# Layer 0's preparation in a new order: context scaled after its transpose, values with their bias, first x tiles normalised early

## The chip, the cores and the metric

The kernel runs on one core of one Trainium2 chip. A core has TensorE (matrix products and transposes, into PSUM), VectorE, ScalarE, GpSimd, and SyncE, which issues most of the DMAs. Each runs its own instruction stream; they wait for each other on semaphores. The metric is the device time of one execution in microseconds, a median over runs. Lower is better.

## The reference

x has 2 sequences of 2048 tokens of 512 floats; the context has 2 x 154 rows of 512. Layer 0 is a pre-norm cross-attention with 8 heads, followed by a small recurrence and a modulation:

```python
x = _layernorm(builder_state, g1, beta1)
base_n = _layernorm(base_state, g1, beta1)          # the context
x = residual + _mha(x, base_n, W_qkv, b_qkv, W_o, b_o)
xn = _layernorm(x, g2, beta2)
U = (xn @ W_in.T + b_in) @ Bmat                     # then s = silu(s @ A.T) + u, token by token
x = residual + ssm_out                              # ssm_out = states @ Cmat
mod = program_probs.mean(axis=1) @ W_prog.T + b_prog
return x + mod[:, None, :]
```

Layer 1 is a post-norm cross-attention with 16 heads over the same context, with a mask. All is float32.

## The kernel before

The program is a chain of four blocks, each with its own five instruction streams; the next block begins when all five of the block before are through. `prepare_layer0` loads weights and context and brings them into the form that the layer's matmuls want; `run_layer` works through x for layer 0; `scan_and_prepare_layer1` and `run_layer` again follow. Products in the layers use a float32 split into a high and a low part (three matmuls each, lines 187 to 189). The layers' order is a table of due times (`TILE`, `UNIT` and their like, sorted in `places`): each item is a piece of work of one kind, and every engine takes its own kinds in that order.

In `prepare_layer0` the order is the list `jobs`. TensorE runs the jobs in turn, job n into PSUM bank n modulo 8; ScalarE evacuates each bank and counts `drained`; VectorE and GpSimd have streams written by hand. The kinds of job: `ctxT` transposes the normalised context (three groups: 128 rows of each batch, and the remaining 26 rows of both), `wT` transposes one 128-row chunk of W_qkv or W_o (4 chunks for each of keys, values, queries, output), `keys` and `values` are the context's projections, `aa`, `wprogT`, `mean`, `mod` prepare the recurrence and the modulation, `wu` and `ubias` are W_in times Bmat and its bias, and `bo` sends the values' bias through W_o.

The first norm's scale g1 and shift beta1 sit in the weights: for each of the 12 chunks of W_qkv VectorE takes a product sum with beta1 (line 502, which gives a bias) and multiplies the chunk by g1 (line 505); the transpose of the chunk waits for that. The values' bias goes through W_o and is added to b_o:

```python
jobs += [("values", g) for g in range(3)]
jobs += [("aa", 0), ("wprogT", 0), ("mean", 0), ("wu", 0), ("bo", 0), ("ubias", 0), ("mod", 0), ("mod", 1)]
```

At the end ScalarE spreads the remainder values over partitions of v (eight copies, line 459). x is not touched in preparation. `run_layer` loads each tile of 128 tokens (`LD`, line 941), takes its statistics on VectorE and the factors on GpSimd (`LN`), normalises it on GpSimd (`LP`, line 1201), transposes it (`XT`, line 988), splits it (`XH` on ScalarE, line 1066, `XL` on VectorE, line 1129), and the query products `Q` follow. One block is two tiles (256 tokens).

Of the kernel before, what the change touches and what calls it, by code (L numbers as in the profile page):

```python
# [21 lines left out]
P = 128  # L22
# [87 lines left out]
def places(layer):  # L110
# [81 lines left out]
def build(nc, a, y_dram):  # L192
    scratch = nc.dram_tensor("x1_dram", (TOKENS, D), F32, kind="Internal").ap()
    with ExitStack() as ctx:
# [14 lines left out]
        with ExitStack() as c1:  # L209
            with ExitStack() as cr:  # L210
                keep["room"] = cr.enter_context(nc.sbuf_tensor("room", [P, 2, KC * 2 * D], F32, side="right"))
                with ExitStack() as c0:
# [5 lines left out]
                        mod=sb0("mod", [P, BATCH, D], F32),  # L218
                    )
                    with ExitStack() as cp:  # L220
                        prepare_layer0(nc, cp, sem, a, keep, l0)
# [118 lines left out]
def prepare_layer0(nc, ctx, sem, a, keep, l0):  # L340
# [6 lines left out]
    g1, b1 = sb("g1_row", [P, D], F32), sb("beta1_row", [P, D], F32)  # L347
    wt = sb("wt", [P, 4, KC, D], F32)
    product_out = sb("product_out", [P, D], F32)
    vbo = sb("values_bias_through_wo", [P, D], F32)  # L350
    wb = sb("wb", [P, NQKV], F32)
    bqkv = sb("bqkv_col", [P, NQKV], F32)
    wbias = sb("wbias", [P, NQKV], F32)
    vb_wide = sb("vb_wide", [P, KC, P], F32)
    cx = cxn = sb("cx", [P, 3, D], F32)
# [4 lines left out]
    win, bm = sb("win", [P, KC, D], F32), sb("bm", [P, KC, P], F32)  # L360
# [9 lines left out]
    ctx_in, row_in, small_in, win_in = sem("p_ctx_in"), sem("p_row_in"), sem("p_small_in"), sem("p_win_in")  # L370
# [3 lines left out]
    biases, filled, drained, split = sem("p_biases"), sem("p_filled"), sem("p_drained"), sem("p_split")  # L374
    mean_ready, vb_ready, bqkv_in = sem("p_mean_ready"), sem("p_vb_ready"), sem("p_bqkv_in")
    v_split, k_split = sem("p_v_split"), sem("p_k_split")
# [7 lines left out]
    rows_order = list(range(KC, NQKV)) + list(range(KC))  # L384
    after_row = {r: n + 1 for n, r in enumerate(rows_order)}
    SMALL = 16 * 13
# [4 lines left out]
    def _(sp):  # L391
        sp.wait_ge(padded, 1)
        for b in range(BATCH):
            sp.dma_start(cx[:, b, :], a["ctx"][b, 0:MAIN, :]).then_inc(ctx_in, 16)
            sp.dma_start(cx[GAP * b:GAP * b + REM, 2, :], a["ctx"][b, MAIN:KEYS, :]).then_inc(ctx_in, 16)
        sp.dma_start(g1[:], load_row(a["g1"])).then_inc(row_in, 16)
        sp.dma_start(b1[:], load_row(a["beta1"])).then_inc(row_in, 16)
        wqkv = a["W_qkv"].rearrange("(m r p) n -> m p r n", p=P, r=KC)
        for m in (1, 2, 0):
            sp.dma_start(nat[:, KC * m:KC * m + KC, :], wqkv[m]).then_inc(w_in[m], 16)  # L400
        sp.dma_start(nat[:, NQKV:, :], a["W_o"].rearrange("(r p) n -> p r n", p=P)).then_inc(w_in[3], 16)

    @block.scalar
    def _(act):
        act.dma_start(bqkv[:], a["b_qkv"].rearrange("(c p) -> p c", p=P), allow_slow_non_contiguous=True).then_inc(bqkv_in, 16)
        act.dma_start(g2[:], a["g2"].rearrange("(c p) -> p c", p=P), allow_slow_non_contiguous=True).then_inc(small_in, 16)
        act.dma_start(b2[:], a["beta2"].rearrange("(c p) -> p c", p=P), allow_slow_non_contiguous=True).then_inc(small_in, 16)
        act.dma_start(b_in[:], a["b_in"].rearrange("(c p) -> p c", p=P), allow_slow_non_contiguous=True).then_inc(small_in, 16)
        for e in range(2):
            act.dma_start(a2[:, STATE * e:STATE * (e + 1)], a["A"]).then_inc(small_in, 16)  # L410
            act.dma_start(keep["cc"][STATE * e:STATE * (e + 1), :], a["Cmat"]).then_inc(small_in, 16)
        act.dma_start(pp[:], a["pp"][:, 0:MAIN, :].rearrange("b p n -> p b n")).then_inc(small_in, 16)
        act.dma_start(wp[:], a["W_prog"].rearrange("(c p) n -> p c n", p=P)).then_inc(small_in, 16)
        act.dma_start(bp[:], load_row(a["b_prog"])).then_inc(small_in, 16)
        act.dma_start(l0["bo"][:], load_row(a["b_o"])).then_inc(small_in, 16)
        act.wait_ge(padded, 3)
        act.dma_start(ppr[0:REM, :, :], a["pp"][:, MAIN:KEYS, :].rearrange("b p n -> p b n")).then_inc(small_in, 16)
        act.dma_start(bm[:, :, STATE:P], a["Bmat"].rearrange("(c p) n -> p c n", p=P)).then_inc(small_in, 16)
        act.dma_start(win[:], a["W_in"].rearrange("(c p) n -> p c n", p=P)).then_inc(win_in, 16)
        for n, (kind, i) in enumerate(jobs):  # L420
            act.wait_ge(filled, n + 1)
            x = bank[n % 8]
            if kind == "ctxT":
                last = evacuate_context(nc, x, ct, ct_rest, i)
            elif kind == "wT":
                m, r = divmod(i, KC)
                last = nc.scalar.activation(wt[:, m, :, P * r:P * r + P], x[:].rearrange("p (k c) -> p k c", k=KC), ACT.Copy)
            elif kind == "keys":
                if i == 0:
                    act.wait_ge(biases, 1)  # L430
                    act.wait_ge(zeroed, 2)
                for e in range(2):
                    rows = slice(HD * e, HD * e + HD)
                    last = keys_high(nc, by_batch(x[rows, :]), wbias[rows, KC + i:KC + i + 1], head_keys(l0, i, e, 0, slice(0, BATCH)))
            elif kind == "values":
                act.wait_ge(zeroed, 2)
                if i < BATCH:
                    last = nc.scalar.activation(main_values(l0, i, 0, False), x[:].rearrange("p (u e d) -> p u e d", e=2, d=HD),
                                                ACT.Copy)
                else:  # L440
                    last = nc.scalar.activation(rest[0:2 * GAP, :], x[0:2 * GAP, :], ACT.Copy)
# [6 lines left out]
            elif kind == "wu":  # L448
                last = nc.scalar.activation(wur[:], x[:].rearrange("p (c n) -> p c n", c=KC), ACT.Copy)
# [4 lines left out]
            elif kind == "bo":  # L454
                last = nc.scalar.activation(vbo[:], x[:], ACT.Copy)
            last.then_inc(drained, 1)
        act.wait_ge(v_split, 3)
        for dst, src in scatter_rest(l0, 0, rest):
            nc.scalar.activation(dst, src, ACT.Copy)

    @block.gpsimd
    def _(pool):
        nc.gpsimd.memset(cx[0:2 * GAP, 2, :], 0.0).then_inc(padded, 1)
        nc.gpsimd.memset(bm[:], 0.0).then_inc(padded, 1)
        nc.gpsimd.memset(ppr[:], 0.0).then_inc(padded, 1)
# [6 lines left out]
        nc.gpsimd.memset(l0["kbd"][:].bitcast(F32), 0.0).then_inc(zeroed, 1)  # L472
        nc.gpsimd.memset(l0["v"][:].bitcast(F32), 0.0).then_inc(zeroed, 1)
# [804 lines left out]
```

## Time and profile before

| what | value |
|---|---|
| median of 3 runs | 1290.81 us (1289.27 to 1291.46) |
| profiled execution, its own time | 1288.69 us |
| its span, first to last instruction | 1286.9 us |
| TensorE busy | 1226.9 us (95%) |
| VectorE, ScalarE, GpSimd busy | 881.2, 733.7, 752.8 us (68%, 57%, 58%) |
| preparation of layer 0 ends, next block begins | 65.69 us |
| first transpose, first query matmul of layer 0 | 72.92 us, 77.64 us |

The profile is of one execution; its time is 1.8 us longer than its span, since a run also has a little around the first and the last instruction. PE stands for TensorE's matmuls, PEld for its weight loads, DVE for VectorE, ACT for ScalarE, POOL for GpSimd, SP for SyncE; L502 is line 502 of the kernel. A float32 matmul shows as two records.
### The profile page before, as it was taken

To read this page: it belongs to the slowest core of one execution; us is meant where nothing else is said; L and a number is where in the kernel's file an instruction comes from. 1 tells how busy PE (TensorE), PEld (TensorE's weight loads), DVE (VectorE), ACT (ScalarE), POOL (GpSimd) and SP (SyncE) were. 2 spreads that over 40 slices of the span, in tenths; PEclk is the share of its full clock that TensorE was granted. 3 is DMA by queue.
4 is the path that set the end of the run, shared out by engine and by line. 5 is a ranking of instruction groups with operands and counts; after the bars stand their busy time and mean duration, and the time that the engine had idled before them with its cause. 6 is when DMAs were issued, how large, how long until landed. Compare 5 with 4: busy or idle time off the path is not lost.

```text
span 1286.9 us, 27618 instructions
## 1 busy us (share of the span) xinstructions
PE 1226.9 (95%) x8331; PEld 1093.2 (85%) x8331; DVE 881.2 (68%) x2882; ACT 733.7 (57%) x2528; POOL 752.8 (58%) x1435
## 2 busy tenths in 40 slices
PE   5869999999999969989999999999999999999996
PEld 3559999999999954369999999999999999999995
DVE  6547777877877733767766777676677677767764
ACT  2437666666666624246665655665666566656662
POOL 5047887887787752034546645664665566466556
PEclk9979999999999989989999999999999999999999
DMA  8033212212212112420001101101100010011000
GB/s 235 1 109 140 84 52 73 75 51 75 75 50 66 50 50 98 103 66 2 9 26 34 32 5 33 34 10 50 50 34 10 26 34 10 26 34 34 10 9 34
DMA packets 44160, 64.32 MB, mean 50 GB/s; under 512 B 14213, under 2 KB 16517, under 8 KB 44013
## 3 DMA queue, kind: packets, MB, share of 16 engines
q1 hardware_dynamic: 38348, 60.32, 15.2%
q10 hardware_dynamic: 5665, 2.22, 0.7%
q8 instruction: 70, 1.15, 0.4%
q14 instruction: 77, 0.63, 0.2%
HBM read 44.49 MB, written 18.04 MB: 49 GB/s over the span
## 4 chain that ended last, share of the span: by engine, by line
PE 56%; POOL 0%; DVE 0%; ACT 0%; POOLq 0%; issue 0%; DVEq 0%
PE bank L187 15%; PE bank L189 15%; PE bank L188 14%; PE bank L1024 7%; PE bank L995 2%; PE bank L1035 1%; PE bank L1034 1%; PE bank L988 1%; DVE ring_l L1172 0%; POOLq L237 0%; ACT L1097 0%; POOL ring_l L1241 0%; POOL ring_l L1245 0%; ACT probs_l L1097 0%; POOL ring_l L1231 0%
## 5 line engine op out<-in xcount | busy, mean ns | idle before, releaser
L1216 POOL TENSOR_TENSOR normed_l<-probs_l,inv_l 128x256 f32<-128x256 f32 x384 | 235.6, 613 | 354.1 <-DVE inv_l L1156 348.3
L1097 ACT ACTIVATE probs_l<-bank,least_l 128x154 f32<-128x154 f32 x768 | 291.2, 390 | 6.6 <-DVE least_l L1144 3.3
L1080 ACT ACTIVATE probsT_high_l<-bank 128x384 fp32r<-128x384 f32 x384 | 189.2, 493 | 145.3 <-PE bank L1024 144.3
L1160 DVE TENSOR_TENSOR probsT_low_l<-bank,probsT_high_l 128x384 fp32r<-128x384 f32 x384 | 211.1, 550 | 45.5 <-ACT probsT_high_l L1080 44.4
L187 PE MATMUL bank<-xT_high_l,wq_high 128*128 128x256 f32 x768 | 233.4, 304 | 3.7 <-DVE xT_low_l L1129 3.7
L189 PE MATMUL bank<-xT_high_l,wq_low 128*128 128x256 f32 x768 | 218.1, 284 | 0.0
L188 PE MATMUL bank<-xT_low_l,wq_high 128*128 128x256 f32 x768 | 217.8, 284 | 0.0
L1149 DVE CUSTOM_DVE_ANT_0 bank<-bank,mask 128x154 f32<-128x154 f32 x512 | 152.1, 338 | 66.9 <-PE bank L189 66.9
L1024 PE MATMUL bank<-ident,normed_l 128*128 128x128 f32 x1152 | 187.9, 272 | 0.0
L187 PE MATMUL bank<-wo_high,catT_high_l 128*128 128x512 f32 x384 | 161.3, 420 | 2.5 <-DVE ring_l L1172 2.5
L1024 PEld LDWEIGHTS bank<-ident,normed_l 128*128 128x128 f32 x1152 | 144.7, 141 | 20.4
L1097 ACT ACTIVATION_READ_ACCUMULATOR probs_l<-bank,least_l 128x1 f32 x768 | 159.5, 208 | 0.0
L1087 ACT ACTIVATE catT_high_l<-bank 128x256 fp32r<-128x256 f32 x192 | 74.1, 386 | 144.2 <-PE bank L1035 124.8
L187 PEld LDWEIGHTS bank<-xT_high_l,wq_high 128*128 128x128 f32 x768 | 147.5, 192 | 10.2 <-issue 6.5
L188 PEld LDWEIGHTS bank<-xT_low_l,wq_high 128*128 128x128 f32 x768 | 147.6, 192 | 5.5 <-issue 3.6
L189 PE MATMUL bank<-wo_high,catT_low_l 128*128 128x512 f32 x384 | 151.3, 394 | 0.0
L188 PE MATMUL bank<-wo_low,catT_high_l 128*128 128x512 f32 x384 | 151.2, 394 | 0.0
L189 PEld LDWEIGHTS bank<-xT_high_l,wq_low 128*128 128x128 f32 x768 | 147.2, 192 | 0.0
L1075 ACT ACTIVATE qT_high_l<-bank,nbq 128x256 fp32r<-128x256 f32 x192 | 91.0, 474 | 85.6 <-PE bank L189 85.5
L1220 POOL TENSOR_TENSOR normed_l<-probs_l,inv_l 128x104 f32<-128x104 f32 x384 | 138.4, 360 | 0.0
L187 PE MATMUL bank<-kbd,qT_high_l 128*128 128x308 f32 x384 | 136.5, 355 | 1.3 <-ACT probs_l L1097 1.3
L1137 DVE TENSOR_TENSOR catT_low_l<-bank,catT_high_l 128x256 fp32r<-128x256 f32 x192 | 80.2, 418 | 61.0 <-ACT catT_high_l L1087 60.4
(195 smaller groups left out, 2949.2 us busy)
## 6 DMA issues: line engine op xcount, KB each, us to landing
fresh_l<-in_x_dram SPq DMA_DIRECT2D x32, 256.0 KB, 2.7
ring_l<-in_x_dram SPq DMA_DIRECT2D x32, 256.0 KB, 3.0
x_dram<-out_l SPq DMA_DIRECT2D x32, 256.0 KB, 2.1
ring_l<-x_dram SPq DMA_DIRECT2D x32, 256.0 KB, 2.7
y_dram<-ring_l SPq DMA_DIRECT2D x32, 256.0 KB, 2.0
room<-in_W_qkv_dram SPq DMA_DIRECT2D x3, 1024.0 KB, 13.4
room<-in_Wk_dram SPq DMA_DIRECT2D x1, 2048.0 KB, 8.0
room<-in_Wv_dram SPq DMA_DIRECT2D x1, 2048.0 KB, 7.8
```

What stands on the lines that cost most here:

```text
L187: nc.tensor.matmul(out, sh, mh, start=start, stop=False)
L188: nc.tensor.matmul(out, sh, ml, start=False, stop=False)
L189: return nc.tensor.matmul(out, sl, mh, start=False, stop=stop)
L1024: last = nc.tensor.transpose(PT[it.nth % 2][:, P * c:P * c + P], normed[:, side, P * c:P * c + P], ident[:])
L1075: nc.scalar.activation(qt[0][:, n % QUERIES, :], bank_of["Q", n, 0][:, 0:BLOCK], ACT.Identity, bias=l["nbq"][:, u:u + 1]).then_inc(s["q_hi ...
L1080: nc.scalar.activation(pt[0][:, n % 2, :, P * j:P * j + P], by_chunk(PT[it.nth % 2], 3), ACT.Copy).then_inc(s["pt_high"], 1)
L1097: last = nc.scalar.activation(probs[:, it.nth % PROBS, SECOND * h:SECOND * h + KEYS], S[it.nth % 2][:, KEYS * h:KEYS * h + KEYS], ACT.Exp, ...
L1137: nc.vector.tensor_tensor(low, bank_of["PV", n, 0][:, 0:BLOCK], high.bitcast(F32), ALU.subtract).then_inc(s["O_split"], 1)
L1149: last = nc.vector.tensor_tensor_reduce(out=cols, in0=cols, in1=l["mask"][:, batch_of(block_of(n)), :], scale=1.0, scalar=NO_KEY, op0=ALU. ...
L1160: nc.vector.tensor_tensor(low, by_chunk(PT[it.nth % 2], 3), high.bitcast(F32), ALU.subtract).then_inc(s["pt_split"], 1)
L1216: nc.gpsimd.tensor_tensor(y[:, 0:2 * P].rearrange("p (h k) -> p h k", h=2), mains, by.unsqueeze(2).to_broadcast([P, 2, MAIN]), ALU.mult)
L1220: nc.gpsimd.tensor_tensor(twice, rest.unsqueeze(1).to_broadcast([P, 2, 2, REM]), by.unsqueeze(1).unsqueeze(3).to_broadcast([P, 2, 2, REM]) ...
```

## The change

The first norm's scale and shift are applied to the context after its transpose, where they are one number per partition: four ScalarE activations for the first context group, four VectorE instructions each for the other two. The weights of keys and values go to TensorE as they are loaded; those of the queries are still scaled on VectorE, four chunks instead of twelve. The values get their bias when VectorE takes them out of PSUM, into the context's tile, from which they are split; ScalarE no longer evacuates them, and the product of the bias with W_o is gone. The scatter of the remainder values goes from ScalarE to GpSimd. The first two tiles of x are loaded and normalised in preparation, and their `LD`, `LN`, `LP` are left out of the layer's table. Jobs, loads and memsets get a new order, W_in is loaded into the room of the keys' weights once the keys are done, and most small loads go from ScalarE's queue to SyncE's.

The core of the diff:

```diff
@@ places @@
-                add(at + offs[j], kind, n, j)
+                if layer or n or kind not in ("LD", "LN", "LP"):
+                    add(at + offs[j], kind, n, j)
@@ prepare_layer0 @@
-    jobs = [("ctxT", g) for g in range(3)] + [("wT", r) for r in range(KC, 2 * KC)] + [("keys", u) for u in range(KC)]
+    jobs = [("aa", 0), ("wprogT", 0), ("mean", 0)]
+    jobs += [("ctxT", g) for g in range(3)] + [("wT", r) for r in range(KC, 2 * KC)] + [("keys", u) for u in range(KC)]
+    jobs += [("mod", 0), ("mod", 1)]
     jobs += [("wT", r) for r in list(range(2 * KC, NQKV)) + list(range(KC)) + list(range(NQKV, NQKV + KC))]
-    jobs += [("values", g) for g in range(3)]
-    jobs += [("aa", 0), ("wprogT", 0), ("mean", 0), ("wu", 0), ("bo", 0), ("ubias", 0), ("mod", 0), ("mod", 1)]
+    jobs += [("values", g) for g in (2, 0, 1)] + [("wu", 0), ("ubias", 0)]
...
+    by_dve = [("ctxT", 1), ("ctxT", 2)] + [("values", g) for g in range(3)]
...
     @block.sync
+        sp.dma_start(nat[:, KC:2 * KC, :], wqkv[1]).then_inc(w_in[1], 16)
         sp.dma_start(g1[:], load_row(a["g1"])).then_inc(row_in, 16)
         sp.dma_start(b1[:], load_row(a["beta1"])).then_inc(row_in, 16)
...
+        for j in range(TILES):
+            sp.dma_start(fresh[:, j, :], x_tile(j)).then_inc(x_in, 16)
+        sp.wait_ge(padded, 3)
...
+        sp.wait_ge(filled, after_job["keys", KC - 1])
+        sp.dma_start(win, a["W_in"].rearrange("(c p) n -> p c n", p=P)).then_inc(win_in, 16)
...
     @block.scalar
+        act.dma_start(g1c[:], column(a["g1"]), allow_slow_non_contiguous=True).then_inc(col_in, 16)
+        act.dma_start(b1c[:], column(a["beta1"]), allow_slow_non_contiguous=True).then_inc(col_in, 16)
+        act.dma_start(bqk[:], column(a["b_qkv"][0:2 * D]), allow_slow_non_contiguous=True).then_inc(col_in, 16)
...
             if kind == "ctxT":
-                last = evacuate_context(nc, x, ct, ct_rest, i)
+                act.wait_ge(col_in, 16 * 3)
+                for k in range(KC):
+                    last = with_affine(ct[:, k, 0:MAIN], x[:, P * k:P * k + P], k)
...
     @block.vector
+        dve.wait_ge(col_in, 16 * 3)
+        for g in (1, 2):
+            x = job_bank("ctxT", g)
+            dve.wait_ge(filled, after_job["ctxT", g])
+            for k in range(KC):
+                if g < BATCH:
+                    last = with_affine(ct[:, k, SECOND:SECOND + MAIN], x[:, P * k:P * k + P], k)
...
+        for g in (2, 0, 1):
+            w = MAIN if g < BATCH else 2 * GAP
+            dve.wait_ge(filled, after_job["values", g])
+            full = cx[0:w, g, :]
+            step.then(nc.vector.tensor_tensor(full, job_bank("values", g)[0:w, :], bv[0:w, :], ALU.add))
+            dve.sem_inc(v_kept, 1)
+            if g < BATCH:
+                high, low = (main_values(l0, g, 0, part) for part in (False, True))
+                step.then(nc.vector.tensor_copy(high, whole(full)))
+                nc.vector.tensor_tensor(low, whole(full), high.bitcast(F32), ALU.subtract)
...
     @block.tensor
-                if i < NQKV:
-                    pe.wait_ge(scaled, after_row[i])
+                if i < KC:
+                    pe.wait_ge(scaled, i + 1)
                 else:
-                    pe.wait_ge(w_in[3], 16)
+                    pe.wait_ge(w_in[i // KC], 16)
@@ run_layer @@
-                pe.wait_ge(s["tile_normed" if layer == 0 else "SS_drained"], it.nth + 1)
+                if layer == 0:
+                    after(pe, s["tile_normed"], it.nth + 1 - TILES)
+                else:
+                    pe.wait_ge(s["SS_drained"], it.nth + 1)
```

In GpSimd's stream of the preparation, around the context's normalisation, before the change (cx is the context, kbd and v hold layer 0's keys and values, hu the recurrence's states):

```order
L472 MEMSET kbd 128x4928
L473 MEMSET v 128x4096
L475 TENSOR_TENSOR ctx_rstd<-ctx_mv,ctx_minus_half 128x3
L477 TENSOR_TENSOR ctx_shift<-ctx_mv,ctx_rstd 128x3
L481 TENSOR_SCALAR cx<-cx,ctx_rstd,ctx_shift 128x512 x2
L481 TENSOR_SCALAR cx<-cx,ctx_rstd,ctx_shift 64x512
L484 MEMSET hu 64x4128
L486 MEMSET hu 64x32
```

and with it:

```order
L493 TENSOR_TENSOR ctx_shift<-ctx_mv,ctx_rstd 128x3
L497 TENSOR_SCALAR cx<-cx,ctx_rstd,ctx_shift 128x512 x2
L497 TENSOR_SCALAR cx<-cx,ctx_rstd,ctx_shift 64x512
L500 MEMSET kbd 128x4928
L501 MEMSET bm 128x512
L502 MEMSET v 128x4096
L503 MEMSET hu 64x4128
L505 MEMSET hu 64x32
L508 TENSOR_TENSOR x_rstd<-x_mv,ctx_minus_half 128x2
L510 TENSOR_TENSOR x_shift<-x_mv,x_rstd 128x2
L513 TENSOR_SCALAR fresh<-fresh,x_rstd,x_shift 128x512 x2
L518 COPY v<-values_rest 26x4x64 x8
```

The memsets of kbd, bm and v have moved from ahead of the context's normalisation to behind it; the normalisation of two x tiles (fresh) and the eight scatter copies have come in at the end.

TensorE's jobs of the preparation behind the keys, before (room holds the loaded weights, wt the transposed ones, cnT the transposed context):

```order
L578 MATMUL bank<-cnT,wt 128x320 x16
L573 MATMUL bank<-ident,room 128x128 x48
L585 MATMUL bank<-wt,cnT 128x512 x8
L585 MATMUL bank<-wt,cnT_rest 64x512 x4
L589 MATMUL bank<-ident,a 128x64
L592 MATMUL bank<-ident,wprog 64x128 x4
L595 MATMUL bank<-ones,pp 64x1
L596 MATMUL bank<-ones,pp_rem 64x1
L595 MATMUL bank<-ones,pp 64x1
L596 MATMUL bank<-ones,pp_rem 64x1
L601 MATMUL bank<-bm,win 128x128 x16
L614 MATMUL bank<-wt,vb_wide 128x512 x4
```

and after:

```order
L638 MATMUL bank<-cnT,wt 128x320 x16
L671 MATMUL bank<-wprogT,mean_wide 128x512 x2
L632 MATMUL bank<-ident,room 128x128 x48
L645 MATMUL bank<-wt,cnT_rest 64x512 x4
L645 MATMUL bank<-wt,cnT 128x512 x8
L662 MATMUL bank<-bm,wt 128x128 x16
L667 MATMUL bank<-b_in_col,bm 128x1
L668 MATMUL bank<-beta_col,wu_raw 128x1
```

The modulation (wprogT) has moved ahead of the twelve weight chunks, the small jobs on a, wprog and pp to the program's start, out of this piece, and the product with vb_wide, the bias through W_o, is gone.

VectorE at the seam between preparation and layer 0, from the last weight split to the first queries, before (normed_l and ln_constants_l are the layer's own tiles, xT_low_l the low half of the transposed x):

```order
L549 TENSOR_TENSOR bo<-bo,values_bias_through_wo 128x512
L552 TENSOR_TENSOR mod<-mod,bprog_row 128x512 x2
L220 UNCONDITIONAL_BRANCH
L1103 UNCONDITIONAL_BRANCH
L1105 MEMSET normed_l 128x1152
L1107 MEMSET ln_constants_l 128x1 x4
L1111 BN_STATS stats_l<-fresh_l 128x6
L1113 BN_AGGR mv_l<-stats_l 128x2
L1111 BN_STATS stats_l<-fresh_l 128x6
L1113 BN_AGGR mv_l<-stats_l 128x2
L1129 TENSOR_TENSOR xT_low_l<-bank,xT_high_l 128x4x128 x2
```

and after:

```order
L327 CAST wu_high<-wu_scaled 128x512
L333 TENSOR_TENSOR wu_low<-wu_scaled,wu_high 128x512
L222 UNCONDITIONAL_BRANCH
L1163 UNCONDITIONAL_BRANCH
L1165 MEMSET normed_l 128x1152
L1167 MEMSET ln_constants_l 128x1 x4
L1189 TENSOR_TENSOR xT_low_l<-bank,xT_high_l 128x4x128 x2
L1171 BN_STATS stats_l<-fresh 128x6
L1173 BN_AGGR mv_l<-stats_l 128x2
L1224 SCALAR_TENSOR_TENSOR qT_low_l<-bank,nbq,qT_high_l 128x256 x2
```

The statistics of the first two tiles have left the seam; what comes before the first query's low half (qT_low_l) is the next tile's statistics, as before.

## Rows read from the trace of the kernel before

**Rows 1.** Timeline of 60:100; columns: start, us, engine, line, operation, idle before

```profile
62.05 3.39 ACT L459 ACTIVATE v<-values_rest 26x256 fp32r<-26x256 f32 x8
...
65.69 0.52 POOL L1181 MEMSET cx<- 64x512 f32 x1 [47.92 <-POOLq L220]
...
66.01 1.02 DVE L1105 MEMSET normed_l<- 128x1152 f32 x1 [3.26 <-PEq L220]
...
69.56 0.69 DVE L1111 BATCH_NORM_STATS2 stats_l<-fresh_l 128x6 f32<-128x512 f32 x1 [2.50 <-DMA fresh_l<-in_x_dram]
...
72.92 1.12 PE L988 MATMUL bank<-ident,fresh_l 128*128 128x128 f32 x4 [11.52 <-POOL fresh_l L1201]
...
74.70 0.69 DVE L1129 TENSOR_TENSOR xT_low_l<-bank,xT_high_l 128x512 fp32r<-128x512 f32 x1 [3.43 <-ACT xT_high_l L1066]
...
77.64 0.58 PE L187 MATMUL bank<-xT_high_l,wq_high 128*128 128x256 f32 x1 [1.41 <-DVE xT_low_l L1129]
```

**Rows 2.** Timeline of the first 25 us, the same columns

```profile
3.08 0.60 ACTq L410 DMA_DIRECT2D a<-in_A_dram  x1
...
6.80 3.51 POOL L473 MEMSET v<- 128x4096 f32 x1
...
9.28 1.06 DVE L497 TENSOR_SCALAR ctx_mv<-ctx_mv 128x3 f32<-128x3 f32 x1
...
11.70 2.26 POOL L481 TENSOR_SCALAR cx<-cx,ctx_rstd,ctx_shift 128x512 f32<-128x512 f32 x3
...
12.61 2.56 PE L317 MATMUL bank<-ident,cx 128*128 128x128 f32 x12 [12.61 <-POOL cx L481]
...
14.66 0.69 DVE L502 CUSTOM_DVE_ANT_0 product_out<-room,beta_row 128x512 f32<-128x512 f32 x1 [4.32 <-DMA room<-in_W_qkv_dram]
...
21.95 3.57 PE L578 MATMUL bank<-cnT,wt 128*128 128x320 f32 x6 [0.69 <-ACT wt L427]
```

**Rows 3.** Timeline of 25:60, the same columns

```profile
30.46 1.04 ACT L263 ACTIVATE kbd<-bank,wbias 64x308 fp32r<-64x308 f32 x2 [1.11 <-PE bank L578]
...
37.76 1.23 DVE L327 TENSOR_SCALAR wq_high<-wt 128x2048 fp32r<-128x2048 f32 x1 [1.40 <-ACT wt L427]
...
49.21 0.27 PE L589 MATMUL bank<-ident,a 64*128 64x64 f32 x1
...
50.53 3.84 PE L601 MATMUL bank<-bm,win 128*128 128x128 f32 x32
...
55.03 1.26 DVE L545 TENSOR_SCALAR wu_scaled<-wu_raw,g_col 128x128 f32<-128x128 f32 x4 [3.73 <-ACT wu_raw L449]
...
56.79 0.69 DVE L331 TENSOR_TENSOR wu_low<-wu_scaled,wu_high 128x512 fp32r<-128x512 f32 x1
...
57.64 0.28 PE L606 MATMUL bank<-b_in_col,bm 128*128 128x1 f32 x2
...
59.52 0.17 ACT L451 ACTIVATE ubias<-bank 128x1 f32<-128x1 f32 x1 [1.08 <-PE bank L607]
```

**Rows 4.** Groups by line, 0:66; busy us and mean ns, then idle before

```profile
L578 PE MATMUL bank<-cnT,wt 128*128 128x320 f32 x32 | 10.6, 498 | 0.7 <-ACT wt L427 0.7
...
L610 PE MATMUL bank<-wprogT,mean_wide 64*128 64x512 f32 x4 | 2.0, 615 | 0.0
...
L511 DVE TENSOR_SCALAR nbq<-wbias 128x4 f32<-128x4 f32 x1 | 0.2, 169 | 0.0
```

**Rows 5.** Timeline of 478:490, TensorE alone

```profile
482.77 2.56 PE L317 MATMUL bank<-ident,cx 128*128 128x128 f32 x12 [0.82 <-PEq L224]
```

**Rows 6.** Windows of 1 us; PE, PEld, DVE, ACT, POOL busy, PEclk, DMA share, GB/s

```profile
83.00:84.00 1.00, 1.00 (x8) 1.00 (x8) 0.32 (x1) 0.48 (x1) 0.00 (x0) 0.73 0.00 0
...
486.00:487.00 1.00, 1.00 (x4) 0.54 (x4) 0.00 (x0) 0.09 (x1) 1.00 (x1) 0.85 1.03 414
```

**Rows 7.** DMA issues of 0:70; KB each, median us from issue to landing

```profile
win<-in_W_in_dram ACTq DMA_DIRECT2D x1, 1024.0 KB, 17.2
...
bqkv_col<-in_b_qkv_dram ACTq DMA_DIRECT2D x1, 6.0 KB, 3.0
```

More of the change, by code:

```diff
@@ L413, in _ @@
[L413 to L418, printed above, removed]
@@ L498, in _, with with_affine @@
         nc.vector.tensor_scalar(mv[:, :, 1], mv[:, :, 1], EPS, None, ALU.add).then_inc(ctx_stats, 1)
+        def with_affine(dst, src, k):
+            return nc.vector.tensor_scalar(dst, src, g1c[:, k:k + 1], b1c[:, k:k + 1], ALU.mult, ALU.add)
+        dve.wait_ge(drained, drains["mean", 0])
+        dve.wait_ge(consts, 2)
+        for b in range(BATCH):
+            nc.vector.tensor_scalar(mean_wide[:, b, :], ones[0:64, :], mean[:, b:b + 1], None,
+                                    ALU.mult).then_inc(mean_ready, 1)
@@ L512, in _ @@
-        dve.wait_ge(consts, 2)
-        dve.wait_ge(biases, 2)
-        for k in range(KC):
-            nc.vector.tensor_scalar(vb_wide[:, k, :], ones[:], wbias[:, 2 * KC + k:2 * KC + k + 1], None,
-                                    ALU.mult).then_inc(vb_ready, 1)
         for i in range(KC):
-            x = bank[(after_job["keys", i] - 1) % 8]
-            dve.wait_ge(drained, after_job["keys", i])
+            x = job_bank("keys", i)
+            dve.wait_ge(drained, drains["keys", i])
             for e in range(2):
@@ L522, in _ @@
                 high, low = (head_keys(l0, i, e, part, slice(0, BATCH)) for part in range(2))
-                ins = keys_low(nc, by_batch(x[rows, :]), wbias[rows, KC + i:KC + i + 1], low, high)
+                ins = keys_low(nc, by_batch(x[rows, :]), bqk[rows, KC + i:KC + i + 1], low, high)
             ins.then_inc(k_split, 1)
+        step.then(nc.vector.tensor_tensor(wbias[:], bqk[:, 0:KC], wb[:], ALU.add))
+        nc.vector.tensor_scalar(l0["nbq"][:], wbias[:], -SCALE, None, ALU.mult)
+        dve.wait_ge(small_in, SMALL)
@@ L539, in _ @@
-        dve.wait_ge(drained, after_job["mean", 0])
-        for b in range(BATCH):
-            nc.vector.tensor_scalar(mean_wide[:, b, :], ones[0:64, :], mean[:, b:b + 1], None,
-                                    ALU.mult).then_inc(mean_ready, 1)
-        dve.wait_ge(drained, after_job["wu", 0])
+        for j in range(TILES):
+            dve.wait_ge(x_in, 16 * TILES)
+            step.then(nc.vector.bn_stats(x_stats[:, j, :], fresh[:, j, :]))
+            step.then(nc.vector.bn_aggr(x_mv[:, j, :], x_stats[:, j, :]))
@@ L550, in _ @@
-        for b in range(BATCH):
-            dve.wait_ge(drained, after_job["mod", b])
-            nc.vector.tensor_tensor(l0["mod"][:, b, :], l0["mod"][:, b, :], bp[:], ALU.add)
     @block.tensor
@@ L557, in _ @@
         for n, (kind, i) in enumerate(jobs):
-            after(pe, drained, n - 7)
-            if n >= 8 and jobs[n - 8][0] == "values":
-                pe.wait_ge(v_split, jobs[n - 8][1] + 1)
-            if n >= 8 and jobs[n - 8][0] == "keys":
-                pe.wait_ge(k_split, jobs[n - 8][1] + 1)
+            if n >= 8:
+                was, j = jobs[n - 8]
+                if was == "values":
+                    pe.wait_ge(v_kept, n - 8 - FIRST_VALUES + 1)
+                elif jobs[n - 8] not in by_dve:
+                    pe.wait_ge(drained, drains[jobs[n - 8]])
+                if was == "keys":
+                    pe.wait_ge(k_split, j + 1)
+                if was == "ctxT" and j:
+                    pe.wait_ge(c_kept, j)
             x = bank[n % 8]
@@ L610, in _ @@
                 last = nc.tensor.matmul(x[:], mean_wide[:, i, :], wpt[:], start=True, stop=True)
-            elif kind == "bo":
-                pe.wait_ge(vb_ready, KC)
-                for k in range(KC):
-                    last = nc.tensor.matmul(x[:], vb_wide[:, k, :], wt[:, 3, k, :], start=(k == 0), stop=(k == KC - 1))
             last.then_inc(filled, 1)
```

187 lines of the change are left out of this document (105 added, 82 removed).

## The prediction

> **What bounds the kernel now.** I read the page's busy shares first: TensorE 95%, no other engine above 68%. The two layers' steady state is TensorE's, and the change doesn't touch what happens in it. The page's 40 slices then show where TensorE is not busy: the first three, those around the end of layer 0, and one at layer 1's start. The change acts in the first three alone, so the question is by how much the first query matmul of layer 0 moves; what follows it hangs on nothing outside the kernel and moves with it.
>
> That matmul starts at 77.64 us. The timeline back from it [rows 1]: ScalarE scatters the value remainders (8 copies, 3.39 us) until 65.44, with TensorE long done; the next block begins at 65.69; the first x tile is asked for there and reaches VectorE at 69.56; statistics, GpSimd's normalisation, transposes at 72.92 and the evacuations lead to 77.64. From the block's start to the first query matmul pass 11.95 us. Of the preparation I read two more pieces. At its start [rows 2] the keys' weights are there at 14.66, every chunk of them is multiplied by the scale on VectorE before TensorE may transpose it, and the keys' matmuls begin at 21.95. At its end [rows 3] TensorE goes from the values (done 49.21) through small jobs, the U weights (50.53), the bias through W_o, the U bias (57.64 to 59.52) and the modulation.
>
> **The change, part by part.**
>
> *To the keys' first matmul.* VectorE ends the context's statistics with tiny instructions on 128x3 elements. The first takes 1.06 us and ends at 10.34, just behind GpSimd's memset of v, which ends at 10.31 [rows 2]; its like takes 169 ns with GpSimd idle [rows 4]. So a GpSimd instruction can hold VectorE until it ends. The change puts that memset behind the context's normalisation.
>
> The Trainium skill (SBUF — State Buffer, "Who interferes with whom") has this as an exclusive lock: a GpSimd instruction and a VectorE cast, copy or tensor_scalar that uses both ports wait for each other's whole length. The trace agrees (1.06 against 0.17). The rule also speaks against this change, which puts a scatter and a normalisation on GpSimd beside new casts on VectorE. By it every one of those casts could wait for a whole GpSimd instruction, and the time would be up to 1.7 more than the sum below; with no such waits it would be 0.5 less.
>
> GpSimd's normalisation so starts at 11.70 - 0.85 = 10.85, the context's transposes at 11.76 (0.91 behind it and 2.56 long, as now), and they end at 14.3. The keys' weights need VectorE no more and are asked for ahead of two 256 KB rows; even landing at 14.66 they would cost 0.4. Sixteen transposes at 1.12 us a four (the half-clock row of [rows 1]) end at 18.8; from the last transpose to the keys pass 0.69 [rows 2]: 19.45, 2.5 earlier. The affine evacuations (four on ScalarE, eight on VectorE; a quarter to a third of a microsecond each, as the scaling of the U weights, 1.26 for four) end beside these transposes. The three program jobs put first run while TensorE has nothing else. The memset of kbd, moved behind the normalisation, has 1.2 times the elements of v's 3.51 us and ends by 17.5, before the first key is evacuated.
>
> *Keys to values.* From 21.95 to 49.21 are 27.26 us. The modulation joins them: 2.0 [rows 4]. Against that stands the clock. The keys take 10.6 us for 32 records; late in them ScalarE evacuates a group in 1.04 after 1.11 of waiting for it [rows 3], 2.15 a group and 8.6 for all four. So the first run at half clock (1.2 GHz), and before them TensorE had done spaced transposes. In the changed order transposes run without a gap from 11.76 to 18.8. Elsewhere twelve gapless transposes begin at 482.77 [rows 5], and within the microsecond 486 the granted clock is back at full [rows 6]. By the first case nothing changes, by the second the keys run at 2.4 GHz from their start, 2.0 less. I take the second, as the nearer: 27.26 + 2.0 - 2.0, values done at 46.7. The twelve later weight transposes stay paced by ScalarE's evacuations, as now.
>
> *Tail.* From the U matmuls' start at 50.53 to the end of the scaled weights' last half (56.79 + 0.69) are 6.95 us. This chain stays and starts right at 46.7: 53.65. The U bias, whose wait for the U weights' evacuation lay behind the bias product, now shows that wait, but ends sooner: 55.03 - 50.53 + 1.88 + 0.17 = 6.55. W_in, now asked for when the keys are done (28), would be there by 45.3 even at its present 17.2 us [rows 7]. Gone from the path are the small jobs (1.3), the bias product, the modulation behind it, and the scatter.
>
> *What could be later than the tail.* VectorE: the query weights' split starts at 37.76 now, 15.81 behind the keys, so at 35.26. Both splits take at most 8.0 (1.23 for a high half [rows 3], four times 0.69 for a low one), x's statistics 1.8, three groups of values at most 2.1 each (three instructions up to 0.69): 51.4. The scaling can start at 46.7 + 4.5 = 51.2. So there is no room, and I charge 0.5 for waits on GpSimd (bounds 0 and 2.2, three casts behind a GpSimd instruction of 0.75). GpSimd: x's normalisation goes from 45.1 to 48.0 (1.36 as between 10.34 and 11.70, then 0.75 a tile), then come the eight copies. A GpSimd copy of 26x256 is not in the trace; ScalarE's took 0.42, a GpSimd instruction with twice the elements 0.75 [rows 1, 2]. With 0.07 of wait each, they end between 51.9 and 54.6; I take the middle: hidden (upper end 0.4). Block end 54.15, next block 0.25 later as now: 54.4, 11.3 earlier.
>
> *Start of layer 0.* Load, statistics and normalisation of the first tiles are gone. Left are TensorE's entry (0.4; VectorE enters 0.32 after the block began), 1.12 of transposes, 0.66 to the first subtract and 0.69 for it; the second tile's transposes follow at once, so its subtract ends 4.05 after the start [rows 1]. VectorE's memsets (1.02 and four small ones) end before the first subtract. 11.95 - 4.05 = 7.9, at half clock. The next tile's statistics now stand behind a load that is asked for with the first transposes, and ahead of the first query's low half on VectorE. It lands some 3.9 later (69.56 less the block's start), 5.5 after the start; the low half has its data only after 6.5. Free.
>
> *Sum.* 11.3 + 7.9 = 19.2. The profiled execution took 1288.69 us (span 1286.9): 1269.5. It lies 2.1 under the runs' median of 1290.81, and the forecast is for such runs: 1271.6.
>
> **Rivals.**
>
> The clock stays low through the keys, for which the kernel's own start speaks. The 2.0 is then not given: 1273.6.
>
> The clock is up from the context's transposes on and stays up over the seam. The keys' weights then go at ScalarE's pace, 0.6 a chunk (2.0 less), the layer's transposes give 0.9, and the query matmuls, which now run from 77.64 into the microsecond 83 at half clock [rows 6], 5.6 us, give 2.8: 1271.6 - 5.7 = 1265.9. Against it: TensorE's last dense work ends 4 us before the layer's first transposes, which now, after a pause, run at half clock.
>
> The small loads come late. The context's evacuation now waits for three columns of 2 to 4 KB, issued behind five loads on ScalarE's queue while a megabyte streams on the other; TensorE and both evacuating engines stand behind it. A 6 KB column took 3.0 us from its issue, the slowest load of that queue 17.2 [rows 7]. Eight issues of 0.60 [rows 2] end at 5.7, so they land between 8.7 and 22.9; they are wanted at 12.7. The nearer row is the column's: nothing. At the other end the keys begin at 25: 5.5 lost, 1277.1.
>
> Slower than before: GpSimd's scatter. It holds the block's end and so everything behind it. It begins at 48.0 and stays hidden up to 0.77 us a copy; every 0.1 beyond costs 0.8. From (54.15 + 19.2 - 48.0)/8 = 3.2 us a copy on the whole gain is eaten, over four times the dearer row; 4 us a copy end at 80.0 and give 1297.5. These copies go from one set of partitions to another, which no GpSimd row here does; nothing else speaks for it.
>
> The layer's start doesn't shrink, because the first transposes are released by something that the trace hides behind the normalised tile. Then 1279.5. Against it: the other waits of this instruction are for banks that have been free for microseconds.
>
> **Chances.** Forecast 0.50, low clock 0.20, high clock 0.14, late columns 0.10, no shorter start 0.03, slow scatter 0.03. The range, 1266 to 1278, takes in the first four; the last two lie outside. Two tenths of a percent, 2.6 us, is about what a measurement of this kernel can tell from no change: faster 0.95, within it 0.02, slower 0.03.
>
> **What will show it.** In the changed profile: the context's tiny VectorE instructions at about 0.17 us; the keys' weights transposed without gaps; keys from about 19.5, 0.27 us a record; values done near 46.7; the block's end near 54, with VectorE's U split last; the first query matmul at 58.5, and from there the same distances as before. The forecast is wrong if the layers' own length changes by more than 2 us, if the context's evacuation waits for its columns, or if GpSimd's copies end the preparation.

## The result

The changed kernel takes 1277.12 us (1276.76 to 1279.03, 4 runs); the kernel before took 1291.13 beside it (1289.27 to 1291.8, 4 runs). Ratio 0.9906, 95% interval 0.9890 to 0.9921: faster by 14.0 us where 19.2 were forecast. The profiled execution took 1277.37 (span 1275.6).

The timeline of the changed kernel, from several stretches (columns as in [rows 1]; one line stands for a group of like instructions):

```profile
10.43 0.17 DVE L530 TENSOR_SCALAR ctx_mv<-ctx_mv 128x3 f32<-128x3 f32 x1
...
13.14 2.58 PE L319 MATMUL bank<-ident,cx 128*128 128x128 f32 x12
...
15.65 2.52 PE L632 MATMUL bank<-ident,room 128*128 128x128 f32 x16
...
23.89 2.37 DVE L534 TENSOR_SCALAR cnT<-bank,g_col,beta_col 128x128 f32<-128x128 f32 x8 [9.45 <-DMA bqk_col<-in_b_qkv_dram]
23.95 1.50 ACT L446 ACTIVATE cnT<-bank,beta_col,g_col 128x128 f32<-128x128 f32 x4 [10.54 <-DMA bqk_col<-in_b_qkv_dram]
25.34 2.07 ACT L459 ACTIVATE wt<-bank 128x512 f32<-128x512 f32 x4
...
27.50 10.32 PE L638 MATMUL bank<-cnT,wt 128*128 128x320 f32 x32 [9.33 <-ACT wt L459]
...
55.61 3.73 PE L662 MATMUL bank<-bm,wt 128*128 128x128 f32 x32
...
56.91 4.62 POOL L518 CAST v<-values_rest 26x256 fp32r<-26x256 f32 x8
...
60.27 1.66 DVE L605 TENSOR_SCALAR wu_scaled<-wu_raw,g_col 128x128 f32<-128x128 f32 x4
...
63.40 0.52 POOL L1241 MEMSET cx<- 64x512 f32 x1 [1.88 <-POOLq L222]
...
63.44 1.06 PE L1045 MATMUL bank<-ident,fresh 128*128 128x128 f32 x8 [1.41 <-PEq L222]
...
66.08 0.58 PE L188 MATMUL bank<-xT_high_l,wq_high 128*128 128x256 f32 x1 [1.57 <-DVE xT_low_l L1189]
```

The tiny context instruction takes 0.17 where it took 1.06 [rows 2], and the keys' weights go through TensorE in 2.52 us without a gap. Then TensorE stands still for 9.33 us. The last of the three columns lands at 23.9; ScalarE and VectorE stand idle before it from 13.4 and 14.4; ScalarE then still has its affine part (1.50) and the four weight evacuations queued behind it (2.07). The keys start at 27.50, later than before (21.95, [rows 2]). From the block's end to the first query matmul pass 2.68 us instead of 11.95 [rows 1].

The DMA queues and issues of 0:70 of the changed kernel (q1 is SyncE's queue, q10 ScalarE's; for issues KB each and median us to landing):

```profile
q1 hardware_dynamic: 6574, 8.63, 40.0%
q10 hardware_dynamic: 3121, 0.25, 3.4%
...
room<-in_W_qkv_dram SPq DMA_DIRECT2D x3, 1024.0 KB, 12.7
...
g_col<-in_g_dram ACTq DMA_DIRECT2D x1, 2.0 KB, 11.1
beta_col<-in_beta_dram ACTq DMA_DIRECT2D x1, 2.0 KB, 13.6
bqk_col<-in_b_qkv_dram ACTq DMA_DIRECT2D x1, 4.0 KB, 18.6
```

The forecast had gone by the 6 KB column that took 3.0 [rows 7]; these took 11.1, 13.6 and 18.6. In 14:22 of the same trace, while they land beside the weights, the two queues pass (queue, packets, MB, share of 16 engines):

```profile
q1 hardware_dynamic: 1441, 2.84, 98.2%
q10 hardware_dynamic: 1417, 0.01, 11.3%
```

The windows of the changed kernel (columns as in [rows 6]) show the clock:

```profile
16.00:18.00 2.00, 2.00 (x16) 1.93 (x14) 0.00 (x0) 0.00 (x0) 2.00 (x1) 1.00 1.10 351
...
20.00:22.00 2.00, 0.00 (x0) 0.00 (x0) 0.00 (x0) 0.00 (x0) 2.00 (x1) 0.56 1.09 346
...
28.00:30.00 2.00, 2.00 (x5) 1.24 (x4) 1.93 (x6) 0.00 (x0) 0.00 (x0) 0.50 0.69 202
...
70.00:71.00 1.00, 1.00 (x7) 1.00 (x6) 0.04 (x1) 0.00 (x0) 0.69 (x1) 0.50 0.00 0
71.00:72.00 1.00, 1.00 (x8) 1.00 (x8) 0.00 (x0) 0.39 (x1) 0.00 (x0) 0.78 0.00 0
```

It rises to 2.4 GHz under the keys' weights: the first six of their sixteen transposes start 0.21 us or more apart, the last ten, from 16.9 on, 0.11. It falls to 1.2 GHz in the wait, and the keys begin at half clock; the query matmuls run at half clock into the microsecond 71, as before they did into 83 [rows 6]. The layers have not changed: from the first query matmul to the span's end are 1209.5 us, 1209.3 before.

### The profile page after: what moved, and what is told of

Same layout as the page of the kernel before. It is cut to its first block, busy times and chain, and to the rows that moved or that the text cites. A ratio compares the mean times of both kernels' runs of the same rounds, so it can differ in the third digit from the quotient of the medians.

```text
span 1275.6 us, 27587 instructions
## 1 busy us (share of the span) xinstructions
PE 1219.0 (96%) x8323; PEld 1088.9 (85%) x8323; DVE 875.9 (69%) x2868; ACT 727.4 (57%) x2515; POOL 756.2 (59%) x1437
## 4 chain that ended last, share of the span: by engine, by line
PE 56%; POOL 0%; DVE 0%; ACT 0%; DMA 0%; POOLq 0%; issue 0%
PE bank L188 15%; PE bank L190 15%; PE bank L189 15%; PE bank L1084 7%; PE bank L1052 2%; PE bank L1095 1%; PE bank L1094 1%; PE bank L1045 1%; DMA ring_l<-x_dram 0%; DVE ring_l L1232 0%; DVE xT_low_l L1189 0%; POOLq L239 0%; ACT L1157 0%; POOL ring_l L1301 0%; POOL ring_l L1305 0%
```

## The experiments

All are edits of the changed kernel. Runs 1 to 4 shared ten runs of the kernel before (median 1290.4), 5 to 8 seven (1289.1), the last nine (1289.0). The intervals of runs 1, 2, 4, 5 and 8 overlap, so what separates these five is read from their traces and not from their times.

**1. Columns first on ScalarE's queue.**

```diff
+        act.dma_start(g1c[:], column(a["g1"]), ...).then_inc(col_in, 16)     # and b1c, bqk
         for e in range(2):
             act.dma_start(a2[:, STATE * e:STATE * (e + 1)], a["A"]).then_inc(prog_in, 16)
```

> The three column loads go first on ScalarE's queue, ahead of the five program loads; nothing else is changed. Theory (turns): in the changed kernel the columns land at 15.0, 18.0 and 23.9 us because each of their 2048 four-byte elements takes a turn on the DMA engines against a 2 KB piece of the weights' stream. Issued before that stream they land by 8 us, the keys start near 20 instead of 27.5, and the time is 1270 (1268 to 1272). Rival (own length): 2048 four-byte elements take some 19 us whatever runs beside them. Then they land near 20, the keys start near 24, and the time is 1273 to 1275.

1273.02 us, ratio 0.9881 (0.9852 to 0.9909). The columns landed 2.3 to 4.5 us after their issue and nothing waited for them, so they are not slow by their own length; the time falls into the rival's range all the same, for another reason. Now the program loads were behind. The timeline of this run:

```profile
15.96 0.34 PE L649 MATMUL bank<-ident,a 64*128 64x64 f32 x1 [15.96 <-DMA pp_rem<-in_pp_dram]
...
18.14 3.52 POOL L502 MEMSET v<- 128x4096 f32 x1
18.17 2.59 PE L319 MATMUL bank<-ident,cx 128*128 128x128 f32 x12
...
18.47 3.33 DVE L539 TENSOR_SCALAR mean_wide<-ones,mean 64x128 f32<-64x128 f32 x2 [8.62 <-ACT mean L471]
...
24.52 8.85 PE L638 MATMUL bank<-cnT,wt 128*128 128x320 f32 x32 [0.79 <-ACT wt L459]
```

The three small jobs stand first in TensorE's order, so pp_rem (13 KB) holds the context's transposes until 18.17. The program loads are pieces of 256 bytes, and in 12:14 of this trace ScalarE's queue passes 325 packets beside 322 of SyncE's: they too go one for one. A load's place in the queue decides, as the theory had it, but moving one load only passes the wait to the next.

**2. SyncE asks for the values', queries' and output weights only when the columns have landed.**

```diff
+        sp.wait_ge(col_in, 16 * 3)
         sp.dma_start(nat[:, 2 * KC:NQKV, :], wqkv[2]).then_inc(w_in[2], 16)
```

> The columns keep their late place, but SyncE asks for the weights of values, queries and output only when the columns have landed. Theory (turns): with the keys' weights and two rows (1.5 MB) alone beside them the columns land by 13 to 14, the keys start near 18 to 19, the later weights still come in time, 1269 to 1271. Rival (own length): they land at 22 to 24 as before, the held weights come 10 us later than now, and the time is 1277 to 1282.

1269.96 us (1268.03 to 1278.38), ratio 0.9864 (0.9828 to 0.9900). The timeline of this run:

```profile
13.42 1.50 ACT L447 ACTIVATE cnT<-bank,beta_col,g_col 128x128 f32<-128x128 f32 x4 [0.89 <-PE bank L319]
...
19.19 8.85 PE L639 MATMUL bank<-cnT,wt 128*128 128x320 f32 x32 [0.73 <-ACT wt L460]
...
45.83 3.73 PE L663 MATMUL bank<-bm,wt 128*128 128x128 f32 x32
...
53.63 0.52 POOL L1242 MEMSET cx<- 64x512 f32 x1 [1.88 <-POOLq L222]
...
57.02 0.58 PE L188 MATMUL bank<-xT_high_l,wq_high 128*128 128x256 f32 x1 [1.41 <-DVE xT_low_l L1190]
```

The loads are the same, and so is their order on their queue; only the weights behind them start later. In 11:12, where SyncE's loads run out (columns as in the packets above):

```profile
q10 hardware_dynamic: 1662, 0.01, 93.0%
q1 hardware_dynamic: 26, 0.03, 9.3%
```

Nothing waits for a column any more: without the weights ScalarE's queue passes in one microsecond more packets than in the eight of 14:22 beside them. This is the kernel that the forecast described: keys at 19.19 (forecast 19.45) and at full clock from their start (8.85 for 32 against 10.6, [rows 4]), next block at 53.6 (54.4), queries at 57.02 (58.45).

**3. x tiles loaded and normalised in the layer again**, as in the kernel before.

```diff
-                if layer or n or kind not in ("LD", "LN", "LP"):
-                    add(at + offs[j], kind, n, j)
+                add(at + offs[j], kind, n, j)
```

> The changed kernel with the first two x tiles loaded and normalised in the layer again, as before; all else as changed. If the gain at the layer's start is what the two traces show (block start to first query matmul 11.95 before, 2.68 changed), the time rises by 8.5 to 9 us, to about 1286; half a microsecond may come back since GpSimd's and VectorE's work on x leaves the end of the preparation. Rival: the tiles' 512 KB in the early stream are part of what makes the columns late; then the preparation ends 1 us or more earlier and the time rises by under 8, to 1284 or less.

1285.77 us (7 runs), ratio 0.9967 (0.9955 to 0.9978): 8.65 more than the changed kernel. In its trace the first transposes begin at 70.00 and the queries at 74.72, 10.8 behind the block's start at 63.91. By the two ratios to the kernel before it is 7.9. So some 8 to 8.65 of the 14.0 us come from this part. The rival is out: the last column landed at 23.5 instead of 23.9, and the preparation ended 0.5 later, not earlier.

**4. Columns as sixteen rows of 512 bytes, turned by one transpose on TensorE.**

```diff
+        act.dma_start(vec[KC * i:..., :], row.rearrange("(c p) -> c p", p=P)).then_inc(col_in, 16)
...
+                last = nc.tensor.transpose(x[:, 0:4 * KC], vec[:], ident[0:4 * KC, 0:4 * KC])
```

> The three columns are loaded as 16 rows of 512 B and turned into columns by one transpose on TensorE and one copy on ScalarE. Theory (turns): what counts is the number of pieces, 16 instead of 2048; the columns are there by 6 us, the context's evacuation waits for nothing, the keys start at 18.5 to 19.5 and at full clock, 1266 to 1269. Rival: any small load that shares the engines with the weights' stream comes late whatever its number of pieces; then the keys start after 22 and the time is 1272 or more.

1272.49 us, ratio 0.9860 (0.9843 to 0.9876). The rows are transposed at 4.47 and the columns evacuated from 6.17, but pp_rem again came late, at 14.73, and the keys at 23.89: the rival's start and time. The edit changes two things, rows and first place in the queue. Run 1 had first place alone; its columns were there at 6.3 and its time is the same within the intervals, so what the rows alone are worth was not run.

**5. Run 4 with the small jobs behind the transposes of the keys' weights.**

```diff
-    jobs = [("cols", 0), ("aa", 0), ("wprogT", 0), ("mean", 0)]
+    jobs = [("cols", 0)]
...
+    jobs += [("aa", 0), ("wprogT", 0), ("mean", 0)] + [("keys", u) for u in range(KC)]
```

> The columns come as rows with one transpose, as in the run before (1272.5 us), where the three small jobs on a, wprog and pp, first in TensorE's order, waited for the last program load until 14.73 and held the context's transposes to 16.96. Here these jobs stand behind the transposes of the keys' weights, and VectorE's mean_wide behind the copy of the remainder. Theory (the start is set by whichever small load is late and stands first in an engine's order): the context's transposes begin when it is normalised, near 12.0, keys near 18.8, 5 us earlier, and the time is 1267.5. Rival (the weights or the late part of the preparation set the time by now, VectorE above all, for which the forecast saw no room): keys still early, but the values or the U split do not move with them, and the time stays at 1270 to 1272.5.

1269.76 us (1266.39 to 1273.58), ratio 0.9842 (0.9824 to 0.9860). Keys at 19.19, near the theory's 18.8; the rest of the gain did not come, as the rival said. VectorE's timeline beside GpSimd's in this run:

```profile
18.25 3.52 POOL L504 MEMSET v<- 128x4096 f32 x1
...
19.49 5.89 DVE L555 TENSOR_SCALAR mean_wide<-ones,mean 64x128 f32<-64x128 f32 x2 [1.64 <-ACT mean L473]
...
21.71 3.53 POOL L505 MEMSET hu<- 64x4128 f32 x1
...
30.64 4.45 DVE L270 SCALAR_TENSOR_TENSOR kbd<-bank,vec_cols,kbd 64x308 fp32r<-64x308 f32 x8
```

Two instructions that take 0.47 alone (run 9) took 5.89, to the end of GpSimd's two memsets. The low keys behind them ended at 35.1, and the weight transposes, which wait for the keys' banks, spread from 29.91 to 38.4.

**6. TensorE kept busy at the seam**: eight transposes behind the U bias, nine ahead of the first query matmul, into unread banks.

```diff
+                if layer == 0 and n == 0:
+                    for c in range(9):
+                        nc.tensor.transpose(bank[:, P * (c % 2):P * (c % 2) + P], ident[:], ident[:])
                 pe.wait_ge(s["x_split"], TILES * (block_of(n) + 1))
```

> The changed kernel with idle TensorE filled at the seam: eight transposes behind the U bias and nine more between the first tiles' transposes and the first query matmul, into banks that nothing reads. In the changed kernel the granted clock fell to 0.50 at about 65 and the query matmuls ran at half clock from 66.08 into the microsecond 71. Theory (the clock falls because TensorE pauses): the clock stays at 1.00 over the seam, the query matmuls have 0.12 us a record instead of 0.21 from their start, and the time is 2.5 less, 1274.6. Rival (what the query matmuls save is waited for at once, since ScalarE's softmax of the first block sets the pace behind them): the clock stays up but the time changes by less than 1 us. Second rival (clock falls all the same): the added transposes cost 0 to 1.5, 1277 to 1278.6.

1278.14 us, ratio 0.9912 (0.9896 to 0.9929). The time is the second rival's. The clock fell under the eight added transposes and was back at 65.8, ahead of the nine:

```profile
62.26 1.85 PE L671 MATMUL bank<-ident,room 128*128 128x128 f32 x8
...
67.57 0.38 PE L188 MATMUL bank<-xT_high_l,wq_high 128*128 128x256 f32 x1 [0.43 <-DVE xT_low_l L1195]
67.79 0.28 PE L189 MATMUL bank<-xT_low_l,wq_high 128*128 128x256 f32 x1
```

so the block ended 1.0 later and the queries came 1.5 later (0.36 of both was there before the seam, the U matmuls beginning at 55.97 instead of 55.61), but at full clock; from them to the context's transposes of layer 1 are 402.68 us instead of 405.13. So the half-clock queries cost 2.45 us that nothing in layer 0 gives back; 0.96 of it is left at the end of that layer. The time shows none of it: from there to the first query matmul of layer 1 are 78.61 us here and 76.94 in the changed kernel, a stretch that the edit doesn't touch and that takes 75.2 to 78.6 us in the traces of this case.

**7. No scatter of the remainder values.**

```diff
-        for n, (dst, src) in enumerate(scatter_rest(l0, 0, rest)):
-            nc.gpsimd.tensor_copy(dst, src).then_inc(pool_step, 1)
```

> The changed kernel without the eight GpSimd copies of the value remainders; this part of the values is left out of the computation. In the changed kernel they take 4.62 us beside VectorE's last value casts and the scaling of the U weights, which took 1.66 for four instead of 1.26. Theory (the copies are hidden but hold VectorE now and then): the scaling is back at 1.26 to 1.35, the block ends 0.4 to 0.6 earlier, and the time is 1276.6. Rival (GpSimd's copies cost nothing, the scaling is long for another reason): no change at 1277.1 and 1.66 again. Second rival (the copies end the preparation): 2 us or more less.

1277.71 us, ratio 0.9915 (0.9899 to 0.9932). The scaling of the U weights took 1.24 instead of 1.66, and from the U matmuls' start to the next block are 7.15 us instead of 7.79: GpSimd's copies are hidden but hold VectorE for 0.64. The time shows nothing of it, since here the layer's first transposes fell to half clock (1.94 for eight instead of 1.06) and the queries began at 66.29.

**8. Run 4 with the later weights held until the program loads are there.**

```diff
+        sp.wait_ge(prog_in, 16 * 5)
         sp.dma_start(nat[:, 2 * KC:NQKV, :], wqkv[2]).then_inc(w_in[2], 16)
```

> The columns come as rows with one transpose, the order of the jobs is the changed kernel's, and SyncE asks for the values', queries' and output weights only when the five program loads have landed. Theory (small loads are late because the weights' stream on the other queue takes turns with them): the program loads land by 9, the small jobs are over when the context is normalised, keys start near 18.9 and the time is 1267.5, as with the jobs moved. Rival (the program loads are slow by themselves, or the weights are now late): pp_rem still lands behind 12, or the transposes of the values' weights wait for their load, and the time stays at 1270 or above.

1270.44 us, ratio 0.9855 (0.9839 to 0.9872). The rival's value: pp_rem still came at 12.79, with only the context, the keys' weights and two rows beside it, and the keys at 21.85. The later weights were worth 1.9 us of its landing (14.73 without the hold). The rest is in part the same turns: in 5:13 of this trace ScalarE's queue passes 902 packets for 0.22 MB beside 872 of SyncE's. Why only 29 of the 902 fall into 6:8 is open.

**9. Run 5 with VectorE's two held instructions behind the scaling of the queries' weights**, and transposes at the seam: five ahead of the U bias, six behind it, nine ahead of the queries.

```diff
             nc.vector.tensor_tensor(nat[:, r, :], nat[:, r, :], g1[:], ALU.mult).then_inc(scaled, 1)
+        nc.vector.tensor_copy(ct_rest[:]..., rests)
+        dve.wait_ge(drained, drains["mean", 0])                               # and mean_wide
```

> The run with the columns by transpose and the three small jobs behind the transposes of the keys' weights (1269.8 us, keys from 19.19, values begun at 38.37 against 35.28 in the run that holds the weights), with VectorE's copy of the remainder and its mean_wide moved behind the scaling of the queries' weights, and the same added transposes at the seam. In the run before mean_wide took 5.89 us for two instructions while GpSimd's memsets of v and hu ran (18.25 to 25.24), so VectorE's low keys ended at 35.1 and four transposes of weights waited for their banks. Theory (the memsets held these two instructions, and through them the banks): the scaling runs at once from 16.5, the low keys follow ScalarE's high ones, the 48 transposes run in 5.5, values begin near 35.3, and with the seam at full clock the time is 1266 to 1267. Rival (the casts and low keys themselves are slow beside GpSimd, or the scaling is held as well): low keys still end behind 33, values begin behind 37, and the time is 1268 or more.

1265.88 us (1265.05 to 1268.19, 5 runs), ratio 0.9817 (0.9798 to 0.9836): the lowest median of all; the changed kernel's ratio is 0.9906. Its timeline:

```profile
17.92 8.88 PE L640 MATMUL bank<-cnT,wt 128*128 128x320 f32 x32
...
25.71 0.47 DVE L561 TENSOR_SCALAR mean_wide<-ones,mean 64x128 f32<-64x128 f32 x2
...
28.64 5.46 PE L634 MATMUL bank<-ident,room 128*128 128x128 f32 x48
...
55.54 0.56 PE L188 MATMUL bank<-xT_high_l,wq_high 128*128 128x256 f32 x1
```

The banks are free, the 48 transposes take 5.46, values begin at 34.03. At the seam the theory was half right: the clock fell to half at 53 all the same and the nine transposes took 2.13, ending 0.2 behind the data of the queries, but it was back in the microsecond 56, and to the end of layer 0 are 403.04 us instead of the 405.18 of run 5. Of the 6.45 us by which layer 0 ends earlier than in run 5, 4.31 lie ahead of the queries (1.27 already ahead of the keys, where the context's transposes began 0.34 earlier and those of the keys' weights took 2.50 instead of 3.43), 2.14 behind their start. The medians of the two kernels are only 3.9 apart: the traced execution is the slowest of run 5 and the fastest of run 9.

The same transposes in the kernel of run 2 were expected to give 1267.3, or 1269 to 1270.5 if the clock fell during the U bias all the same. It fell in the microsecond 52, behind the U bias, and the time was 1269.1 against 1270.0, ratio 0.9842 (0.9821 to 0.9863): no gain clear of the spread. In that trace the distance from the first query matmul to the context's transposes of layer 1 did shrink, to 402.84 from 405.07, but the queries began 1.0 later and the untouched stretch behind took 78.32 instead of 75.31.

## Why the prediction was wrong

By its own steps, in profiled executions. One of its own signs of being wrong came: the context's evacuation waited for its columns.

- *To the keys' first matmul* failed. The tiny instructions (0.17), the gapless weight transposes and ScalarE's lag were as forecast; "The nearer row is the column's: nothing" was not. The keys began at 27.50 instead of 19.45: 8.05 lost. The forecast took the landing from a column that was issued first on its queue, ahead of the weights' stream, and its sum charged nothing for the megabyte on the other queue. With the stream held back (run 2) the keys begin at 19.19, so the rest of the step was right to 0.3 in sum (the context's transposes 0.5 later than forecast, those of the keys' weights shorter).
- Why it was so long: the last column's 1024 elements land over 5.9 us (18.0 to 23.9, issue plus landing of the last two), 64 on each of 16 engines if they are spread evenly, 92 ns each. In 18:24 the engines move 341 GB/s, 21.3 each: 2 KB in 96 ns. So each 4-byte element waited for one 2 KB piece of a weight row. The packets show it: 1417 on ScalarE's queue beside 1441 on SyncE's in 14:22, one for one, and 1662 in one microsecond where the weights are held back. The Trainium skill (DMA: Bandwidth & Descriptors, "Queues, rings and completion order") has an engine taking turns between queues by packet, with some 9 to 17 descriptors in one. The turns agree. The number does not: in each tenth of a microsecond of 16:17 there start 16 to 20 elements and 16 to 19 weight pieces, about one of each per engine, and no bursts.
- The rival of the late columns was what happened, and its mechanism was right. Its price, 5.5, was too low: the columns landed at 23.9 and not at 22.9, from there to the keys it allowed 2.1 where ScalarE's affine part (1.50) and the weight evacuations queued behind it (2.07) took 3.6, and it left out the clock, which falls in the pause. That its time of 1277.1 was met is luck: the 2.1 us between the profiled execution and the median, carried over, were not there in the changed kernel (1277.37 and 1277.12).
- *Keys to values*: 28.11 to the U matmuls against 27.26, 0.86 over, because of that clock. With the columns early it was 26.64, and the keys ran at full clock from their start: the 2.0 was rightly taken, for a kernel without the pause.
- *Tail*: 7.79 from the U matmuls to the next block, forecast 7.70. Waits on GpSimd, charged at 0.5, were 0.64 (run 7). The scatter took 0.58 a copy, ended at 61.53 and stayed hidden.
- *Start of layer 0*: 2.68 instead of 4.05. About half of that is the clock, which was still up under the first transposes; in run 2, where it was not, it was 3.4. Of the other half 0.36 is TensorE's entry, 0.04 where 0.4 was charged. Removing the part costs 7.9 to 8.65, forecast 7.9.

Together 8.05 + 0.86 + 0.09 - 1.37 = 7.63, and the first query matmul came at 66.08 instead of 58.45.

## What to carry to other kernels

A DMA is priced by what is in flight on all queues when it is issued, not by the duration of its like on an idle queue; a column of single elements beside a weights stream was the worst case here. What helped was to ask for it ahead of the stream (runs 1 and 4) or to hold the stream back (run 2). Sent as rows and transposed it is 16 pieces instead of 2048, which the one-for-one turns speak for, but rows in the late place were not tried. When a load becomes a condition of the first stage, everything queued behind the waiting instruction on its engine is part of the price, and so is the clock that the pause loses. Work that nobody waits for yet (small jobs, a broadcast) doesn't belong ahead of the chain that everybody waits for, and VectorE's copies and scalings don't belong beside long memsets on GpSimd.

## What the runs showed of the hardware

- A VectorE tensor_scalar of 64x128, 0.47 for two alone, took 3.33 beside one GpSimd memset and 5.89 across two; product sums and multiplications beside the same memsets kept their 0.69 (runs 2 and 9). A memset only writes, so a GpSimd instruction need not read to hold VectorE. The Trainium skill (SBUF — State Buffer, "Who interferes with whom") says which engine issues first decides who waits, for the whole instruction; these rows agree.
- With two queues busy, packets went one for one whatever their size: 4 bytes against 2 KB (1417 and 1441 in 14:22 of the changed kernel), 256 bytes against 2 KB (325 and 322 in 12:14 of run 1). Alone, ScalarE's queue passed 1662 of 4 bytes in a microsecond (run 2).
- In the changed kernel the clock rose to 2.4 GHz near 16.9, under sixteen transposes that followed twelve others; in runs 2, 5 and 9, where no pause came behind those sixteen, the keys ran at 2.4 GHz from their start (8.85 to 8.88 for 32).
- Single runs of run 5's kernel lie far apart, 1266.39 to 1273.58, with mean granted clocks of 0.989 to 0.985; the traced one was the slowest and needs 2.7 us more than run 2 from the queries to the end, 2.1 of it between the context's transposes of layer 1 and that layer's first query matmul. Where the other runs lose less is open, since only one of them has a trace.
